# A cross-attention and routed FFN kernel on one core: K and Q kept per pair of heads, half-height passes side by side in row halves

## The chip, the core and the metric

The kernel runs on one core of a Trainium2 chip. The core has TensorE (PE, matmuls, with PEld for its weight loads), VectorE (DVE), ScalarE (ACT), GpSimd (POOL) and SyncE (SP, which issues most transfers). PE reads SBUF and writes PSUM, which has 8 banks of 512 fp32 columns in 128 partitions. The metric is the device time of one execution in microseconds; lower is better. The time of a kernel is the median of its runs.

## The reference

16 sequences of 100 rows and 256 channels attend to a context of 361 rows and 192 channels with 16 heads of 64 channels; then comes a feed-forward part with one shared expert and one of seven routed experts per row.

```python
x = x + _L0_xattn_ref(_layernorm(x), ctx_768, Wq, Wkv, Wproj, bproj)
#   q = x @ Wq;  k, v = split(y @ Wkv);  16 heads of 64
#   softmax(q k^T * 64**-0.5) v, then @ Wproj + bproj
x = x + _L0_ffn_ref(_layernorm(x), router_w, routing_bias, sw1, sw2, sw3, ew1, ew2, ew3)
#   shared = (silu(h @ sw1.T) * (h @ sw3.T)) @ sw2.T
#   the expert of the largest sigmoid(h @ router_w.T + bias), p its probability
#   0.5 / w * shared + p * expert(h) / w, with w = 0.5 + p
```

## The kernel before, in words

Each engine has its own instruction stream, and semaphores order them; the order on an engine is the one in which the code is written. To keep fp32 precision with the fast single-pass type fp32r, many operands are split into a high part (a copy into fp32r) and a low part (the rest), and a product is the sum of hi*lo, lo*hi and hi*hi.

**Projection of the context.** The 192 channels of the context y are 128 (part a) and 64 (part b). `ya_hi` and `ya_lo` are the parts of a. `yb_hl` holds the high part of b in partitions 0 to 63 and its low part in 64 to 127, and the weights of b are stored twice, so that one pass of 128 rows does two half-height products. K (`project_kq`, 128 channels of a head pair by 362 columns, line 547) and V (`project_v`, 121 rows of the context by 512 channels, line 558) take five passes each. The Q projection of the same head pair (line 549) is plain fp32 and lies in the same PSUM bank as K.

**Heads.** `kT` has 16 slots of 128 partitions, one per head: its high part in partitions 0 to 63, its low part in 64 to 127. ACT writes the high parts (line 812) and the scaled Q twice (`q_raw`, line 817, four copies), DVE the low parts of K (line 1005), POOL `q_hi` and `q_lo` (lines 453 and 455). The scores of a head are then two passes of 128 rows (line 616).

**The attention loop.** `each_step` runs 128 steps of a head pair, n = 0 to 127, eight to a batch (g = 0 to 7). In a step PE does: the scores of step n (616), the values product of step n-2 in 64-column halves (631), the output projection of n-3 (642), the transposes of the probabilities of n-1 (650), for g = 1 to 6 one tile of V of the next batch (558), for g = 7 transposes of x (594), for g = 0 the router's logits (600), and K and Q of the next batch (547, 549). The scores have one PSUM buffer of two banks, K/Q one bank, V one bank. On the other engines: DVE takes the row maximum (1035), ACT the exponentials (847), DVE the reciprocal (1040), POOL the scaling of the probabilities (468). Ahead of the loop PE projects all V tiles and K/Q pairs of batch 0 into several banks (lines 567 to 587).

**The routed tiles.** Behind the attention stage and the shared expert come up to 19 tiles of 128 rows, each of one expert (`routed`). Per tile PE transposes x (749), does the up product (771), the down product of the tile before (782), and the transposes of h (790). ACT rounds the next expert's up weights (917), DVE and POOL subtract the low parts (1245, 518), ACT does the silu (955, 956), DVE multiplies (1286, 1287). `meta` holds two numbers per row, its weight and its place; DVE copies them out of the tile (1236) and then from `meta_in` to `meta` (1284), and `finish` uses them.

## Time and profile before

| | |
|---|---|
| median of 3 runs | 925.9 us (925.48 to 926.18) |
| the profiled execution | 923.9 us, span 922.1 us |
| PE busy | 841.8 us, 91% of the span |
| DVE, ACT, POOL busy | 609.5, 597.8, 516.6 us |
| mean PE clock granted | 0.975 of full |

The page's forty slices and the timeline give the stages: the start up to 34.5 us, the attention loop to about 659 us, the shared expert to about 774 us, the routed tiles to the end. A matmul's end in these views is modelled and lies behind the start of the next, so the pace of PE is read from start to start. In the shapes, `64x362` is partitions by elements, and `64*100` for a matmul is rows by columns of the array. `[1.27 <-DVE hT L1287]` says that the engine was idle for 1.27 us before this and which instruction ended that.

### The profile page before, as it was taken

To read this page: it belongs to the slowest core of one execution; us is meant where nothing else is said; L and a number is where in the kernel's file an instruction comes from. 1 tells how busy PE (TensorE), PEld (TensorE's weight loads), DVE (VectorE), ACT (ScalarE), POOL (GpSimd) and SP (SyncE) were. 2 spreads that over 40 slices of the span, in tenths; PEclk is the share of its full clock that TensorE was granted. 3 is DMA by queue.
4 is the path that set the end of the run, shared out by engine and by line. 5 is a ranking of instruction groups with operands and counts; after the bars stand their busy time and mean duration, and the time that the engine had idled before them with its cause. 6 is when DMAs were issued, how large, how long until landed. Compare 5 with 4: busy or idle time off the path is not lost.

```text
span 922.1 us, 18136 instructions
## 1 busy us (share of the span) xinstructions
PE 841.8 (91%) x6110; PEld 728.8 (79%) x6111; DVE 609.5 (66%) x1205; ACT 597.8 (65%) x1710; POOL 516.6 (56%) x544
## 2 busy tenths in 40 slices
PE   7699999999999999999999999997869997988884
PEld 5688888888888888888888888886658886767673
DVE  3487766667676667767677666766566454787772
ACT  3887777777777787777777877785322233445442
POOL 3676666667566666666666666553362511455553
PEclk9899999999999999999999999998879999999998
DMA  8900000000000000000000000000061203711111
GB/s 265 290 18 2 17 2 17 7 13 16 0 16 0 16 16 0 16 0 16 16 0 16 0 0 0 1 1 1 15 277 36 83 25 129 310 22 33 20 25 16
DMA packets 17440, 40.39 MB, mean 44 GB/s; under 512 B 2322, under 2 KB 13338, under 8 KB 16122
## 3 DMA queue, kind: packets, MB, share of 16 engines
q1 hardware_dynamic: 13664, 35.82, 11.6%
q0 software_dynamic: 3184, 3.30, 2.0%
q10 hardware_dynamic: 554, 0.78, 0.3%
q8 instruction: 21, 0.34, 0.2%
q14 instruction: 17, 0.14, 0.1%
HBM read 32.06 MB, written 8.16 MB: 44 GB/s over the span
## 4 chain that ended last, share of the span: by engine, by line
PE 70%; ACT 12%; DVE 9%; issue 5%; DMA 1%; POOL 1%; ACTq 0%; DVEq 0%; POOLq 0%
PE ps L558 12%; PE ps L547 12%; PE ps L631 7%; PE ps L616 7%; PE ps L650 6%; PE ps L549 6%; PE ps L642 5%; PE ps L698 5%; ACT q_raw L817 4%; PE ps L771 4%; ACT kT L812 3%; PE ps L728 3%; PE ps L782 2%; DVE kT L1005 2%; PE ps L790 1%
## 5 line engine op out<-in xcount | busy, mean ns | idle before, releaser
L468 POOL TENSOR_TENSOR probs<-probs,rinv 100x722 f32<-100x722 f32 x128 | 178.2, 1392 | 57.9 <-DVE rinv L1040 57.6
L812 ACT ACTIVATE kT<-ps 64x362 fp32r<-64x362 f32 x256 | 120.0, 469 | 92.9 <-PE ps L549 91.2
L1005 DVE TENSOR_TENSOR kT<-ps,kT 64x362 fp32r<-64x362 f32 x256 | 136.6, 533 | 64.1 <-ACT q_raw L817 62.2
L1035 DVE TENSOR_REDUCE nmax<-ps 100x2 f32<-100x722 f32 x128 | 116.0, 907 | 91.1 <-PE ps L616 91.1
L453 POOL TENSOR_TENSOR q_hi<-q_raw,one 128x200 fp32r<-128x200 f32 x128 | 66.8, 522 | 167.9 <-ACT q_raw L817 167.8
L847 ACT ACTIVATE probs<-ps,nmax 100x361 f32<-100x361 f32 x256 | 142.1, 563 | 22.5 <-DVE nmax L1035 19.8
L817 ACT ACTIVATE q_raw<-ps 64x100 f32<-64x100 f32 x512 | 127.3, 249 | 5.9
L1051 DVE COPY pT<-ps 121x600 f32<-121x600 f32 x128 | 100.1, 782 | 5.7 <-PE ps L650 2.0
L650 PE MATMUL ps<-ident,probs 100*121 100x100 f32 x768 | 102.0, 269 | 0.0
L616 PE MATMUL ps<-kT,q_lo 128*100 128x362 f32 x256 | 93.0, 363 | 5.9 <-ACT probs L847 5.7
L631 PEld LDWEIGHTS ps<-pT,v_sb 121*64 121x64 f32 x1536 | 70.7, 138 | 34.6 <-issue 30.3
L631 PE MATMUL ps<-pT,v_sb 121*64 121x100 f32 x1536 | 95.8, 260 | 2.2 <-DVE o_lo L1055 2.0
L650 PEld LDWEIGHTS ps<-ident,probs 100*121 100x121 f32 x768 | 95.0, 189 | 0.5 <-POOL probs L468 0.4
L518 POOL TENSOR_TENSOR w_up_lo<-w_ex,w_up_hi 128x1408 fp32r<-128x1408 f32 x16 | 52.4, 3278 | 74.1 <-ACT w_up_hi L917 36.6
L455 POOL TENSOR_TENSOR q_lo<-q_raw,q_hi 128x200 fp32r<-128x200 f32 x128 | 78.9, 616 | 10.0
L616 PE MATMUL ps<-kT,q_hi 128*100 128x362 f32 x256 | 84.4, 330 | 0.0
L823 ACT ACTIVATE v_sb<-ps 121x512 f32<-121x512 f32 x96 | 57.6, 600 | 32.3 <-PE ps L558 32.3
L549 PE MATMUL ps<-xnT,wq_sb 128*128 (+1 forms) x512 | 75.1, 269 | 0.0
L549 PEld LDWEIGHTS ps<-xnT,wq_sb 128*128 128x128 f32 x512 | 74.2, 191 | 0.0
L547 PE MATMUL ps<-ya_hi,w_lo 128*128 128x362 f32 x128 | 45.8, 357 | 15.4 <-DVE kT L1005 14.5
L847 ACT ACTIVATION_READ_ACCUMULATOR probs<-ps,nmax 100x1 f32 x256 | 51.1, 200 | 0.0
L558 PE MATMUL ps<-w_hi,ya_lo 128*121 128x512 f32 x96 | 45.6, 475 | 4.1 <-POOL yb_hl L428 4.1
(167 smaller groups left out, 1944.7 us busy)
## 6 DMA issues: line engine op xcount, KB each, us to landing
w_ex<-experts SPq DMA_DIRECT2D x7, 2176.0 KB, 12.7
y_raw<-ylay SPq DMA_DIRECT2D x15, 364.0 KB, 3.1
xs_dram<-zeros SPq DMA_DIRECT2D x1, 2838.0 KB, 21.5
w_sh<-experts SPq DMA_DIRECT2D x1, 2176.0 KB, 12.7
xs<-xs_dram SPq DMA_DIRECT2D x16, 129.0 KB, 2.2
w_sh<-wkv SPq DMA_DIRECT2D x2, 1024.0 KB, 7.3
...
```

The source lines that it names most:

```text
L468: pool.tensor_tensor(probs[:, buf, :, 0:LKV], probs[:, buf, :, 0:LKV], rinv[:, buf, :].unsqueeze(2).broadcast_to([LQ, 2, LKV]), ALU.mult). ...
L547: pe.matmul(acc[:, 0:LKE], w[:, 0, a, cols], y[:, par, 0:LKE], start=i == 0, stop=i == 4)
L549: last = pe.matmul(acc[:, Q_AT:Q_AT + LQ], wq_sb[:, k, cols], xnT[:, k, bass.ds(b * LQ, LQ)], start=k == 0, stop=k == CC - 1)
L558: last = pe.matmul(acc[:KT, :], y[:, par, rows], w[:, 1, a, cols], start=m == 0, stop=m == 4)
L616: last = pe.matmul(ps_s[:LQ, h, 0:LKE], qq[:, 2 * g + h, :], kT[:, 2 * g + h, :], start=m == 0, stop=m == 1)
L631: last = pe.matmul(ps_o[64 * h:64 * h + 64, 0:LQ], v_sb[:, pv, j, cols], pT[:, buf, j, h, :], start=j == 0, stop=j == NKT - 1)
L650: last = pe.transpose(ps_t[:KT, h, j * LQ:(j + 1) * LQ], probs[:, 1 - buf, h, j * KT:(j + 1) * KT], ident[:LQ, :LQ])
L812: act.activation(kT[0:64, 2 * g + h, :], acc[64 * h:64 * h + 64, 0:LKE], ACT.Copy)
L817: last = act.activation(q_raw[64 * half:64 * half + 64, g % 2, h, :], acc[64 * h:64 * h + 64, Q_AT:Q_AT + LQ], ACT.Copy, scale=SCALE)
L847: last = act.activation(probs[:, buf, h, 0:LKV], ps_s[:LQ, h, 0:LKV], ACT.Exp, bias=nmax[:, buf, h:h + 1], scale=1.0, accum_out=rsum[:, bu ...
L1005: last = dve.tensor_tensor(kT[64:128, 2 * g + h, :], acc[64 * h:64 * h + 64, 0:LKE], kT[0:64, 2 * g + h, :].bitcast(F32), ALU.subtract)
L1035: dve.tensor_reduce(nmax[:, buf, :], ps_s[:LQ, :, 0:LKV], AX.X, ALU.max, negate=True).then_inc(nmax_ready, 1)
```

## The change

The context's part b is split into `yb_hh` (high part in both halves) and `yb_ll` (low part in both halves). In `w_lo` the part of b holds the high part of the weights in partitions 0 to 63, written by ACT, and the low part in 64 to 127. One full pass then gives hi*hi and lo*hi of b, and hi*lo is left as a pass of 64 rows: `finish_kq` in rows 0 to 63 and `finish_v` in rows 64 to 127, each accumulating onto its bank. In the loop V's finish is put behind the K passes, directly ahead of K's. `kT_hi` and `kT_lo` hold both heads of a pair in one slot, one in each row half, as do `q_hi` and `q_lo`; the scores are three products per head, each of 64 rows, the two heads in turn. ACT, DVE and POOL handle both heads in one instruction. In the routed tiles the copy `meta <- meta_in` goes from DVE to ACT, with its waits, ahead of the silu.

The diff, cut to its core:

```diff
-        yb_hl = sb("yb_hl", [128, 2, LKA], F32R)
-
-        kT = sb("kT", [128, H, LKE], F32R)
-        q_hi = sb("q_hi", [128, H, LQ], F32R)
-        q_lo = sb("q_lo", [128, H, LQ], F32R)
+        yb_hh = sb("yb_hh", [128, 2, LKA], F32R)
+        yb_ll = sb("yb_ll", [128, 2, LKA], F32R)
+
+        kT_hi = sb("kT_hi", [128, PAIRS, LKE], F32R)
+        kT_lo = sb("kT_lo", [128, PAIRS, LKE], F32R)
+        q_hi = sb("q_hi", [128, PAIRS, LQ], F32R)
+        q_lo = sb("q_lo", [128, PAIRS, LQ], F32R)
+        sb("between", [128, 2 * PAIRS * LQ - 2 * LKA])
...
                 if i == 1:
-                    pool.tensor_tensor(yb_hl[:, par, :], y_raw[:, par, 1, :], one[:].broadcast_to([128, LKA]), ALU.mult).then_inc(y_step, 1)
+                    pool.tensor_tensor(yb_hh[:, par, :], y_raw[:, par, 1, :], one[:].broadcast_to([128, LKA]), ALU.mult).then_inc(y_step, 1)
                 if i == 2:
...
                     pool.wait_ge(y_step, 2 * b + 2)
-                    pool.tensor_tensor(yb_hl[64:128, par, :], y_raw[64:128, par, 1, :], yb_hl[64:128, par, :].bitcast(F32), ALU.subtract).then_inc(y_split, 1)
+                    pool.tensor_tensor(yb_ll[:, par, :], y_raw[:, par, 1, :], yb_hh[:, par, :].bitcast(F32), ALU.subtract).then_inc(y_split, 1)
                     pool.wait_ge(y_split, b + 1)
...
-                pair = slice(2 * g, 2 * g + 2)
                 pool.wait_ge(kq_hi_ready, n1)
-                pool.tensor_tensor(q_hi[:, pair, :], q_raw[:, g % 2], one[:].unsqueeze(2).broadcast_to([128, 2, LQ]), ALU.mult).then_inc(q_hi_ready, 1)
+                pool.tensor_tensor(q_hi[:, g, :], q_raw[:, g % 2], one[:].broadcast_to([128, LQ]), ALU.mult).then_inc(q_hi_ready, 1)
                 pool.wait_ge(q_hi_ready, n1)
-                pool.tensor_tensor(q_lo[:, pair, :], q_raw[:, g % 2], q_hi[:, pair, :].bitcast(F32), ALU.subtract).then_inc(q_ready, 1)
+                pool.tensor_tensor(q_lo[:, g, :], q_raw[:, g % 2], q_hi[:, g, :].bitcast(F32), ALU.subtract).then_inc(q_ready, 1)
...
                 cols = slice(g * 128, (g + 1) * 128)
-                parts = ((w_lo, 0, ya_hi), (w_hi, 0, ya_lo), (w_lo, 1, yb_hl), (w_hi, 1, yb_hl), (w_hi, 0, ya_hi))
+                parts = ((w_lo, 0, ya_hi), (w_hi, 0, ya_lo), (w_lo, 1, yb_hh), (w_hi, 0, ya_hi))
+                for k in range(CC):
+                    pe.matmul(acc[:, Q_AT:Q_AT + LQ], wq_sb[:, k, cols], xnT[:, k, bass.ds(b * LQ, LQ)], start=k == 0, stop=k == CC - 1)
                 for i, (w, a, y) in enumerate(parts):
-                    pe.matmul(acc[:, 0:LKE], w[:, 0, a, cols], y[:, par, 0:LKE], start=i == 0, stop=i == 4)
-                for k in range(CC):
-                    last = pe.matmul(acc[:, Q_AT:Q_AT + LQ], wq_sb[:, k, cols], xnT[:, k, bass.ds(b * LQ, LQ)], start=k == 0, stop=k == CC - 1)
-                last.then_inc(kq_in_psum, 1)
+                    pe.matmul(acc[:, 0:LKE], w[:, 0, a, cols], y[:, par, 0:LKE], start=i == 0, stop=False)
+
+            def finish_kq(g, par, acc=ps_kq):
+
+                cols = slice(g * 128, (g + 1) * 128)
+                pe.matmul(acc[:, 0:LKE], w_hi[0:64, 0, 1, cols], yb_ll[0:64, par, 0:LKE], start=False, stop=True).then_inc(kq_in_psum, 1)
...
                 rows, cols = slice(j * KT, (j + 1) * KT), slice(512 * half, 512 * half + 512)
-                parts = ((ya_lo, w_hi, 0), (ya_hi, w_lo, 0), (yb_hl, w_lo, 1), (yb_hl, w_hi, 1), (ya_hi, w_hi, 0))
+                parts = ((ya_lo, w_hi, 0), (ya_hi, w_lo, 0), (yb_hh, w_lo, 1), (ya_hi, w_hi, 0))
                 for m, (y, w, a) in enumerate(parts):
-                    last = pe.matmul(acc[:KT, :], y[:, par, rows], w[:, 1, a, cols], start=m == 0, stop=m == 4)
-                last.then_inc(v_in_psum, 1)
+                    pe.matmul(acc[:KT, :], y[:, par, rows], w[:, 1, a, cols], start=m == 0, stop=False)
+
+            def finish_v(i, par, acc=ps_v):
+
+                j, half = i % NKT, i // NKT
+                rows, cols = slice(j * KT, (j + 1) * KT), slice(512 * half, 512 * half + 512)
+                pe.matmul(acc[:KT, :], yb_ll[64:128, par, rows], w_hi[64:128, 1, 1, cols], start=False, stop=True).then_inc(v_in_psum, 1)
...
                     pe.wait_ge(q_ready, n + 1)
-                    for h in range(2):
-                        for m, qq in enumerate((q_lo, q_hi)):
-                            last = pe.matmul(ps_s[:LQ, h, 0:LKE], qq[:, 2 * g + h, :], kT[:, 2 * g + h, :], start=m == 0, stop=m == 1)
+                    for m, (qq, kk) in enumerate(((q_lo, kT_hi), (q_hi, kT_lo), (q_hi, kT_hi))):
+                        for h in range(2):
+                            rows = slice(64 * h, 64 * h + 64)
+                            last = pe.matmul(ps_s[:LQ, h, 0:LKE], qq[rows, g, :], kk[rows, g, :], start=m == 0, stop=m == 2)
                     last.then_inc(scores_ready, 1)
...
                     project_kq(b + 1, g, 1 - par)
+                    if 1 <= g < 1 + VU:
+                        finish_v(g - 1, 1 - par)
+                    finish_kq(g, 1 - par)
...
                 cols = slice(512 * half, 512 * half + 512)
+                act.activation(w_lo[0:64, 1, 1, cols], w_raw[0:64, 1, 1, cols], ACT.Copy)
                 act.activation(w_hi[:, 1, :, cols], w_raw[:, 1, :, cols], ACT.Copy).then_inc(w_rounded, 1)
             act.wait_ge(ld_wkv[0], 16)
+            act.activation(w_lo[0:64, 0, 1], w_raw[0:64, 0, 1], ACT.Copy)
             act.activation(w_hi[:, 0], w_raw[:, 0], ACT.Copy).then_inc(w_rounded, 1)
...
                 act.wait_ge(kq_in_psum, n1)
-                for h in range(2):
-                    act.activation(kT[0:64, 2 * g + h, :], acc[64 * h:64 * h + 64, 0:LKE], ACT.Copy)
+                act.activation(kT_hi[:, g, :], acc[:, 0:LKE], ACT.Copy)
                 if not (isinstance(n1, int) and n1 < 3):
                     act.wait_ge(q_ready, n1 - 2)
-                for h in range(2):
-                    for half in range(2):
-                        last = act.activation(q_raw[64 * half:64 * half + 64, g % 2, h, :], acc[64 * h:64 * h + 64, Q_AT:Q_AT + LQ], ACT.Copy, scale=SCALE)
-                last.then_inc(kq_hi_ready, 1)
+                act.activation(q_raw[:, g % 2, :], acc[:, Q_AT:Q_AT + LQ], ACT.Copy, scale=SCALE).then_inc(kq_hi_ready, 1)
...
                     act.wait_ge(rh_ready, t)
+                act.wait_ge(xsT_ready, t + 1)
+                if past(t, 1):
+                    act.wait_ge(ry_ready, t - 1)
+                act.activation(meta[:, par, :], meta_in[:, par, :], ACT.Copy)
                 act.activation(silu[:, 0:IM], ps_flat[:, 0:IM], ACT.Silu)
...
                 dve.wait_ge(w_rounded, half + 1)
-                dve.tensor_tensor(w_lo[:, 1, :, cols], w_raw[:, 1, :, cols], w_hi[:, 1, :, cols].bitcast(F32), ALU.subtract).then_inc(w_split, 1)
+                dve.tensor_tensor(w_lo[:, 1, 0, cols], w_raw[:, 1, 0, cols], w_hi[:, 1, 0, cols].bitcast(F32), ALU.subtract)
+                dve.tensor_tensor(w_lo[64:128, 1, 1, cols], w_raw[64:128, 1, 1, cols], w_hi[64:128, 1, 1, cols].bitcast(F32), ALU.subtract).then_inc(w_split, 1)
...
                 dve.wait_ge(kq_hi_ready, n1)
-                for h in range(2):
-                    last = dve.tensor_tensor(kT[64:128, 2 * g + h, :], acc[64 * h:64 * h + 64, 0:LKE], kT[0:64, 2 * g + h, :].bitcast(F32), ALU.subtract)
-                last.then_inc(kq_lo_ready, 1)
+                dve.tensor_tensor(kT_lo[:, g, :], acc[:, 0:LKE], kT_hi[:, g, :].bitcast(F32), ALU.subtract).then_inc(kq_lo_ready, 1)
...
-                dve.wait_ge(xsT_ready, t + 1)
-                if past(t, 1):
-                    dve.wait_ge(ry_ready, t - 1)
-                dve.tensor_copy(meta[:, par, :], meta_in[:, par, :])
                 dve.wait_ge(rsilu_ready, t + 1)
```

On PE, in a step of the attention loop with a V tile (g = 1 to 6), from V to the next scores. Before:

```order
L558 MATMUL ps<-w_hi,yb_hl 121x512
L558 MATMUL ps<-w_hi,ya_hi 121x512
L547 MATMUL ps<-ya_hi,w_lo 128x362
L547 MATMUL ps<-ya_lo,w_hi 128x362
L547 MATMUL ps<-yb_hl,w_lo 128x362
L547 MATMUL ps<-yb_hl,w_hi 128x362
L547 MATMUL ps<-ya_hi,w_hi 128x362
L549 MATMUL ps<-xnT,wq_sb 128x100 x2
L616 MATMUL ps<-kT,q_lo 100x362
L616 MATMUL ps<-kT,q_hi 100x362
L616 MATMUL ps<-kT,q_lo 100x362
L616 MATMUL ps<-kT,q_hi 100x362
```

After:

```order
L564 MATMUL ps<-w_hi,ya_hi 121x512
L549 MATMUL ps<-xnT,wq_sb 128x100 x2
L551 MATMUL ps<-ya_hi,w_lo 128x362
L551 MATMUL ps<-ya_lo,w_hi 128x362
L551 MATMUL ps<-yb_hh,w_lo 128x362
L551 MATMUL ps<-ya_hi,w_hi 128x362
L570 MATMUL ps<-w_hi,yb_ll 121x512
L556 MATMUL ps<-yb_ll,w_hi 128x362
L630 MATMUL ps<-kT_hi,q_lo 100x362 x2
L630 MATMUL ps<-kT_lo,q_hi 100x362 x2
L630 MATMUL ps<-kT_hi,q_hi 100x362 x2
```

Of V the last one or two passes are shown. V and K have four full passes each at their places, Q's projection has moved ahead of K's, and the two passes on `yb_ll` (L570 is `finish_v`, L556 `finish_kq`) now stand directly ahead of the scores, which are six of half height.

On ACT, in the same steps, from the output of a head pair to the next. Before:

```order
L852 ACTIVATE o_hi<-ps 128x100
L822 REGISTER_ALU
L823 ACTIVATE v_sb<-ps 121x512
L810 REGISTER_ALU
L812 ACTIVATE kT<-ps 64x362 x2
L817 ACTIVATE q_raw<-ps 64x100 x4
L845 REGISTER_ALU
L847 ACTIVATE probs,rsum<-ps,nmax 100x361 x2
```

After:

```order
L867 ACTIVATE o_hi<-ps 128x100
L837 REGISTER_ALU
L838 ACTIVATE v_sb<-ps 121x512
L829 REGISTER_ALU
L830 ACTIVATE kT_hi<-ps 128x362
L833 ACTIVATE q_raw<-ps 128x100
L860 REGISTER_ALU
L862 ACTIVATE probs,rsum<-ps,nmax 100x361 x2
```

The two copies to kT and the four to `q_raw` have become one each.

On DVE, in a routed tile, from the low part of the weights to `finish`. Before:

```order
L1245 TENSOR_TENSOR w_up_lo<-w_ex,w_up_hi 128x1408
L1284 COPY meta<-meta_in 128x2
L1286 TENSOR_TENSOR hT<-silu,ps 128x640
L1287 TENSOR_TENSOR hT<-silu,ps 128x64
L1263 REGISTER_ALU
L1264 TENSOR_SCALAR idx_f<-meta 128x1
L1265 TENSOR_SCALAR y_out<-ps,meta 128x256
L1267 SCALAR_TENSOR_TENSOR idx<-meta,idx_f 128x1
```

After:

```order
L1264 TENSOR_TENSOR w_up_lo<-w_ex,w_up_hi 128x1408
L1301 TENSOR_TENSOR hT<-silu,ps 128x640
L1302 TENSOR_TENSOR hT<-silu,ps 128x64
L1282 REGISTER_ALU
L1283 TENSOR_SCALAR idx_f<-meta 128x1
L1284 TENSOR_SCALAR y_out<-ps,meta 128x256
L1286 SCALAR_TENSOR_TENSOR idx<-meta,idx_f 128x1
```

Nothing stands between the subtraction and the product hT now. On ACT, at the same place. Before:

```order
L917 ACTIVATE w_up_hi<-w_ex 128x1408
L917 ISA
L917 ACTIVATE w_up_hi<-w_ex 128x1408
L955 ACTIVATE silu<-ps 128x640
L956 ACTIVATE silu<-ps 128x64
```

After:

```order
L932 ACTIVATE w_up_hi<-w_ex 128x1408
L932 ISA
L932 ACTIVATE w_up_hi<-w_ex 128x1408
L973 ACTIVATE meta<-meta_in 128x2
L974 ACTIVATE silu<-ps 128x640
L975 ACTIVATE silu<-ps 128x64
```

The copy stands between the rounding of the next weights and the silu.

## Rows read from the trace of the kernel before

**Rows 1.** The page, the chain that ended last, its shares by engine.

```profile
PE 70%; ACT 12%; DVE 9%; issue 5%; DMA 1%; POOL 1%; ACTq 0%; DVEq 0%; POOLq 0%
```

**Rows 2.** Timeline of PE, one step: start us, us, engine, line, operation, shape.

```profile
302.68 0.39 PE L616 MATMUL ps<-kT,q_lo 128*100 128x362 f32 x1
...
303.07 0.33 PE L616 MATMUL ps<-kT,q_lo 128*100 128x362 f32 x1
303.23 0.32 PE L616 MATMUL ps<-kT,q_hi 128*100 128x362 f32 x1
303.48 0.74 PE L631 MATMUL ps<-pT,v_sb 121*64 121x100 f32 x12
304.15 0.36 PE L642 MATMUL ps<-wp_hi,o_lo 128*100 128x256 f32 x1
...
305.92 0.40 PE L558 MATMUL ps<-w_hi,yb_hl 128*121 128x512 f32 x1
306.15 0.39 PE L558 MATMUL ps<-w_hi,ya_hi 128*121 128x512 f32 x1
...
307.58 0.39 PE L616 MATMUL ps<-kT,q_lo 128*100 128x362 f32 x1
```

**Rows 3.** Timeline of PE where it goes from 128 to 64 rows.

```profile
726.06 0.28 PE L728 MATMUL ps<-w_hi,h_hi 128*100 128x256 f32 x1
726.27 0.36 PE L728 MATMUL ps<-w_hi,h_lo 64*100 64x256 f32 x1
726.47 0.28 PE L728 MATMUL ps<-w_lo,h_hi 64*100 64x256 f32 x1
726.59 0.27 PE L728 MATMUL ps<-w_hi,h_hi 64*100 64x256 f32 x1
```

**Rows 4.** Timeline of PE, steps 7 and 0 of a batch, with idle time.

```profile
311.00 0.43 PE L547 MATMUL ps<-ya_hi,w_lo 128*128 128x362 f32 x1 [0.38 <-DVE kT L1005]
...
315.42 0.52 PE L600 MATMUL ps<-router_sb,x1T 128*100 128x7 f32 x4 [0.41 <-ACT xnT L837]
```

**Rows 5.** Groups, 100 to 600 us: count, busy us, mean ns, idle.

```profile
L1005 DVE TENSOR_TENSOR kT<-ps,kT 64x362 fp32r<-64x362 f32 x206 | 109.9, 533 | 46.3 <-ACT q_raw L817 44.9
L817 ACT ACTIVATE q_raw<-ps 64x100 f32<-64x100 f32 x412 | 102.4, 249 | 4.8
L812 ACT ACTIVATE kT<-ps 64x362 fp32r<-64x362 f32 x206 | 96.5, 469 | 78.2 <-PE ps L549 77.0
```

**Rows 6.** Timeline of PE, end of the prologue.

```profile
41.31 0.64 PE L547 MATMUL ps<-ya_hi,w_lo 128*128 128x362 f32 x1 [5.97 <-DVE kT L1005]
```

**Rows 7.** Stretches: us, busy PE, PEld, DVE, ACT, POOL, PE clock, DMA.

```profile
41.30:48.86 7.56, 7.55 (x33) 6.87 (x34) 3.45 (x7) 5.87 (x16) 2.86 (x5) 0.65 0.28 101
```

**Rows 8.** Timeline of one routed tile, from the down product on.

```profile
832.71 3.33 POOL L518 TENSOR_TENSOR w_up_lo<-w_ex,w_up_hi 128x1408 fp32r<-128x1408 f32 x1 [1.78 <-ACT w_up_hi L917]
832.76 2.95 PE L782 MATMUL ps<-w_ex,hT 128*128 x12
832.93 3.13 DVE L1284 COPY meta<-meta_in 128x2 f32<-128x2 f32 x1
...
836.97 0.87 PE L790 MATMUL ps<-ident,hT 128*128 128x128 f32 x6 [1.27 <-DVE hT L1287]
```

**Rows 9.** The same timeline of a later routed tile.

```profile
895.48 2.95 PE L782 MATMUL ps<-w_ex,hT 128*128 x12
...
896.53 0.82 DVE L1286 TENSOR_TENSOR hT<-silu,ps 128x640 f32<-128x640 f32 x1 [0.74 <-ACT silu L956]
896.74 3.17 POOL L518 TENSOR_TENSOR w_up_lo<-w_ex,w_up_hi 128x1408 fp32r<-128x1408 f32 x1 [3.09 <-DMA out<-y_out,idx]
...
898.36 0.87 PE L790 MATMUL ps<-ident,hT 128*128 128x128 f32 x6
```

**Rows 10.** Line 1284: duration ns min, median, max; first, last start.

```profile
L1284 DVE COPY meta<-meta_in x15: 157/3131/3139, 776.9 to 903.7; 128x2 f32<-128x2 f32 x15
```

**Rows 11.** Groups, 786 to 922 us: busy us, mean ns, idle, releaser.

```profile
L790 PE MATMUL ps<-ident,hT 128*128 128x128 f32 x84 | 12.2, 282 | 13.4 <-DVE hT L1287 13.4
```

More of the change, by code:

```diff
@@ L156, in build @@
         x1T = sb("x1T", [128, CC, LQ])
-        q_raw = sb("q_raw", [128, 2, 2, LQ])
+        q_raw = sb("q_raw", [128, 2, LQ])
         zeros = sb("zeros", [128, XW])
@@ L572, in _ @@
                 project_v(i, 0, ps[:, V_BANKS[i % len(V_BANKS)], :])
+                finish_v(i, 0, ps[:, V_BANKS[i % len(V_BANKS)], :])
             pe.wait_ge(ld_id, 16)
@@ L587, in _ @@
                 project_kq(0, g, 0, ps[:, KQ_BANKS[g % len(KQ_BANKS)], :])
+                finish_kq(g, 0, ps[:, KQ_BANKS[g % len(KQ_BANKS)], :])
             pe.wait_ge(v_ready, VU)
@@ L995, in _ @@
             dve.wait_ge(w_rounded, 3)
-            dve.tensor_tensor(w_lo[:, 0], w_raw[:, 0], w_hi[:, 0].bitcast(F32), ALU.subtract).then_inc(w_split, 1)
+            dve.tensor_tensor(w_lo[:, 0, 0], w_raw[:, 0, 0], w_hi[:, 0, 0].bitcast(F32), ALU.subtract)
+            dve.tensor_tensor(w_lo[64:128, 0, 1], w_raw[64:128, 0, 1], w_hi[64:128, 0, 1].bitcast(F32), ALU.subtract).then_inc(w_split, 1)
             dve.wait_ge(rstd_ready, 1)
```

## The prediction, made before the changed kernel was run

> **What bounds the kernel now.** I read the page's chain first: TensorE (PE) carries 70% of it and no transfer carries more than 1% [rows 1], so the question is how many microseconds of PE's own queue the change takes out, and which waits of PE it ends. Next the timeline of PE over one step of the attention loop. The loop has 128 steps (16 batches of 8 head pairs). A step in which values of the next batch are projected (g = 1 to 6) lasts 307.58 - 302.68 = 4.90 us, and in it every group of matmuls starts where the last one leaves off: such a step is bound by PE's queue [rows 2]. A full-height pass over 362 columns costs 303.23 - 303.07 = 0.16 us (I use 0.165), one over 512 columns 306.15 - 305.92 = 0.23 us [rows 2]. In steps g = 7 and g = 0 PE waits, once for DVE's kT and once for ACT's xnT [rows 4]. In the last stage (routed tiles) PE stands idle once a tile for DVE's product hT [rows 8, 11]. So there are three terms: pass counts, waits at batch edges and at the start, and one wait per routed tile.
>
> **Edit 1, the passes.** A step with V loses one V pass (0.23), one K pass (0.165) and, if two row halves really run side by side, a fourth of the scores: four passes of 128 rows become three pairs of 64-row passes (0.165 less). It gains the pair finish_v and finish_kq; side by side that pair costs what its longer member costs, 0.23. And it gains one change of PE's shape. Before, a step goes to 64-column tiles and back; after, it goes to 64 rows before the finish, stays there through the scores, goes to 64 columns for the values, and back: one change more.
>
> Do two tiles of the array run side by side here? Line 631 shows it for columns: twelve fp32 passes of 100 columns take 304.15 - 303.48 = 0.67 us with the change back included [rows 2]. Line 782's twelve fp32 passes of 256 columns at full width take 2.95 us [rows 8], 0.25 each, so about 0.10 per 100 columns; one after the other, line 631 would need 1.15 us. Its two column halves do overlap. For row halves no row exists, so the bounds are 0 (fully beside each other) and 0.165 us more for each pair (one after the other); I take 0, since the column case is the nearest and runs paired.
>
> What does a change of shape cost? Line 728 goes from 128 to 64 rows: the step to the first 64-row pass is 726.27 - 726.06 = 0.21 us and to the second 0.20 us, against 0.12 us between the second and third [rows 3]. That is 0.09 + 0.08 = 0.17 us. Going to 64 columns costs 303.48 - 303.23 = 0.25 us against 0.16, 0.09 us before anything else [rows 2]. The weights of the finish have 121 and 128 columns instead of 100, so I take 0.185. Bounds: 0 (all hidden) and 0.27 (a second weight load shown too).
> A V step changes by -0.23 - 0.165 - 0.165 + 0.23 + 0.185 = -0.145 us. There are 15 x 6 = 90 of them: **-13.0 us** (bounds -30 and -5).
>
> **Edit 2, the split of K and Q.** Per head pair ACT did two kT copies of 469 ns and four q_raw copies of 249 ns, 1.93 us; now one of each kind over 128 rows, 0.72 us. DVE did two subtractions of 533 ns, now one; POOL's two are halved in columns [rows 5]. In a V step nobody waits for this, so it is worth nothing there. The ready signals of V and K now both come at the end of the step: ACT then has V's copy, one instruction of 512 columns, to do as well before the next exponentials, less than the 1.2 us that it saves; and these exponentials wait for DVE's maximum anyway. That slack is the cover; without it the later signal would cost the length of that copy, some 0.6 us a step.
> At batch edges it counts. PE waits 0.38 us for kT at g = 7 and 0.41 us for xnT at g = 0 [rows 4]; these idle times are reckoned from a modelled end, which lies 0.33 - 0.16 = 0.17 us behind the next start [rows 2], so the wait in the queue is about 0.55 and 0.58 us. ACT reaches xnT 1.2 us earlier and DVE kT 1.7 us earlier, so both waits go. The pass count of these steps: K still has five (four and the half alone), scores -0.165, one change of shape +0.185, so +0.02. What is late next is DVE at g = 6 and 7: it normalises two blocks of x while POOL works, and its maximum then comes late; I leave 0.1 us of wait. Sum per edge step 0.02 - 0.57 + 0.1 = -0.45, times 29 (15 of g = 7, 14 of g = 0), -13.1; with the last step of that kind **-13.6 us** (bounds -17 and 0).
>
> **Edit 3, the start.** Before the loop PE projects six V tiles and eight K/Q pairs into several banks. The pairs go at ACT's pace, 8 x 1.93 = 15.4 us; afterwards at PE's: 1.20 us (from 306.15 + 0.23 to 307.58 [rows 2]) plus two changes of shape, 1.54, times 8 = 12.3 us: -3.1. The V tiles gain two changes each, 6 x 0.34 = +2.0. After the last pair ACT and DVE need 0.72 + 0.53 instead of 1.93 + 1.07 us [rows 5]: -1.75. Then PE's idle of 5.97 us before the next projection [rows 6] falls to about 1.5. Behind that idle the clock stands at 0.65 of full over 7.56 us [rows 7], that is mostly at 1.2 GHz; with so short a pause I expect most of it at 2.4 GHz and count 1.6 us back. ACT's three extra copies (w_lo's upper halves) lie beside the loads and POOL's split of y. Sum -3.1 + 2.0 - 1.75 - 1.6 = **-4.5 us** (bounds -8 and +1). The last eight steps go at the pace of the softmax and of the split of shared weights: nothing.
>
> **Edit 4, meta goes from DVE to ACT.** This looks like a detail and is the largest term. The copy is of two columns, yet it takes 3131 ns in the median and 157 at least [rows 10]. It starts at 832.93 and ends at 836.06, just as POOL's w_up_lo ends at 832.71 + 3.33 = 836.04 [rows 8]: the copy is held until POOL is done. Behind it in DVE's queue stands the product hT (line 1286), for which PE's transposes wait 1.27 us [rows 8]. In a later tile the copy is over before POOL starts; there hT runs from 896.53, POOL from 896.74, and hT still takes 0.82 us, so hT itself isn't held by POOL; the transposes start 898.36 - 895.48 = 2.88 us after the down product, where the held tile has 836.97 - 832.76 = 4.21 [rows 8, 9]. On ACT the copy stands ahead of the silu and costs at most what a copy of 100 columns does, 0.25 us [rows 5]; hT ends at 897.35 in the later tile, 1.0 us ahead of the transposes [rows 9], so that is covered. Next late is POOL's w_up_lo for the next up product: it ends at 836.04, and transposes at 836.97 - 1.27 = 835.70 that last 0.87 us [rows 8] want it at 836.57, 0.5 us later. The timeline has 12 held tiles of 15; 12 x 1.27 = 15.2, and the group's idle of 13.4 us [rows 11] is the lower count. I take **-15.2 us** (bounds -16 and 0).
> The Trainium skill, "SBUF — State Buffer", "Who interferes with whom", says that a DVE copy in a two-port mode and a GpSimd instruction exclude each other for a whole instruction, and that a DVE instruction with at most one SBUF input outside these modes does not contend. By that rule hT, with one input in PSUM, is free of POOL, and the trace agrees (0.82 us beside POOL, [rows 9]).
>
> **Sum.** The profiled execution took 923.9 us (span 922.1), 2.0 under the median of 925.9. 13.0 + 13.6 + 4.5 + 15.2 = 46.3; 923.9 - 46.3 = 877.6, and in terms of the median **879.6 us**.
>
> **Rivals.**
> A, *row halves run one after the other*: the change doesn't do what it says. Each score pair costs 0.165 more, and the finish of K another 0.165. V steps 4 x 0.165 x 90 = 59, edge steps 3 x 0.165 x 29 = 14: 879.6 + 73.8 = 953.4 us, **slower**. It decides from the point where 46.3 / 73.8 = 63% of the overlap is lost. Against it: the paired columns [rows 2]. Chance 0.07.
> B, *weight loads show in row mode*: two matmuls keep both row halves busy, so a load for the next pass has no free half. Price 0.20 - 0.12 = 0.08 us [rows 3] at three score pairs and the finish, 0.32 x 119 = 38: 917.7 us. Against it: the third 64-row pass follows the second on the same rows after 0.12 us, as at full height [rows 3]. Chance 0.06.
> The Trainium skill, "TensorE: Matmul & The Clock Gate", "The mechanism", says that LDWEIGHTS overlaps matmuls in flight only where the row group differs. Taken at its word it is rival B; the trace here disagrees, by that 0.12 us.
> C, *the edges keep their waits*: DVE, late from the normalisation, sets kT and the maximum as before. Then 13.6 comes back: 893.2 us. Chance 0.10.
> D, *the routed tiles keep their wait*: POOL's split or the copy in front of the silu takes DVE's place. 879.6 + 15.2 = 894.8 us. Chance 0.07.
> The forecast as summed has 0.70, with its own range 867 to 892 (mostly the change of shape).
>
> **Numbers.** 865 to 899 takes in the forecast with its bounds, C and D, and leaves out A and B. Faster by over 0.2% (a measurement of this kernel tells no less from no change): all but A, 0.92; within 0.2% 0.01; slower 0.07.
>
> **What would show it.** Right: a V step of about 4.75 us; matmuls of the scores in pairs that start within a few ns, and pairs 0.165 us apart; finish_v and finish_kq starting together; no DVE or ACT releaser before PE at g = 7 and 0, steps of about 4.3 us there; ACT's meta copy near 0.2 us, and about 2.9 us from down product to transposes. Wrong: score passes all 0.165 us apart (A), 0.25 us between pairs (B), idle on PE named kT, xnT or o_lo at the edges (C), on hT or w_up_lo in the tiles (D). Were the change of shape dearer than 0.33 us, the V steps would gain nothing and the time would be near 893.

## The result, and the profile after

The changed kernel takes **880.5 us** (878.19 to 885.42, 4 runs) beside 926.0 us (925.48 to 927.9) for the kernel before on the same chip: ratio 0.951, 95% interval 0.946 to 0.956. The prediction was 879.6 us. The profiled execution took 882.4 us (span 880.6), 41.5 less than the profiled execution before. A second series of the same kernel (run e8_after_again) gave 878.4 us.

The page after: busy times, and the shares of the chain that ended last ([rows 1] before).

```profile
PE 834.3 (95%) x6366; PEld 696.6 (79%) x6367; DVE 487.6 (55%) x1065; ACT 422.9 (48%) x1216; POOL 465.0 (53%) x544
...
PE 87%; DVE 5%; ACT 3%; DMA 2%; issue 1%; POOL 1%; POOLq 0%; DVEq 0%
```

PE's busy time fell by 7.5 us only, its share of the chain rose from 70% to 87%: most of the gain is waits. DVE has 122 us less to do, ACT 175 us; their shares of the chain fell from 9% and 12% to 5% and 3%.

**A step with V.** The timeline of PE ([rows 2] before).

```profile
277.97 0.32 PE L551 MATMUL ps<-ya_hi,w_hi 128*128 128x362 f32 x1
278.22 0.49 PE L570 MATMUL ps<-w_hi,yb_ll 64*121 64x512 f32 x1
278.22 0.43 PE L556 MATMUL ps<-yb_ll,w_hi 64*128 64x362 f32 x1
278.50 0.38 PE L630 MATMUL ps<-kT_hi,q_lo 64*100 64x362 f32 x2
278.66 0.38 PE L630 MATMUL ps<-kT_lo,q_hi 64*100 64x362 f32 x2
278.82 0.38 PE L630 MATMUL ps<-kT_hi,q_hi 64*100 64x362 f32 x2
279.13 0.73 PE L645 MATMUL ps<-pT,v_sb 121*64 121x100 f32 x12
...
282.99 0.49 PE L570 MATMUL ps<-w_hi,yb_ll 64*121 64x512 f32 x1
```

The two finishes start together, the scores go in pairs (x2) 0.16 us apart, and the step lasts 282.99 - 278.22 = 4.77 us (4.78 in the mean of steps 8 to 119, where it was 4.90). Within a pair the second pass starts 0.056 us behind the first, since the half of V's 512 columns is through its finish later, after 0.33 us, than the half of K's, after 0.27. So the change of shape costs 0.25 where 0.165 was (to 64 rows) and 0.33 behind V's finish where 0.23 was expected: 0.185 together. From the later half's last pass to the 64-column tiles it is 0.25 us, as before.

**Steps g = 7 and g = 0.** The same view ([rows 4] before); line 645, before the change line 631, opens the values product of each step. First the kernel before:

```profile
308.39 0.74 PE L631 MATMUL ps<-pT,v_sb 121*64 121x100 f32 x12
...
313.12 0.74 PE L631 MATMUL ps<-pT,v_sb 121*64 121x100 f32 x12
...
317.88 0.31 PE L631 MATMUL ps<-pT,v_sb 121*64 121x100 f32 x2
```

After:

```profile
293.45 0.74 PE L645 MATMUL ps<-pT,v_sb 121*64 121x100 f32 x12
...
297.60 0.74 PE L645 MATMUL ps<-pT,v_sb 121*64 121x100 f32 x12
...
300.89 0.43 PE L556 MATMUL ps<-yb_ll,w_hi 64*128 64x362 f32 x1
300.89 0.40 PE L630 MATMUL ps<-kT_hi,q_lo 64*100 64x362 f32 x1
...
301.49 0.33 PE L630 MATMUL ps<-kT_hi,q_hi 64*100 64x362 f32 x1
301.75 0.74 PE L645 MATMUL ps<-pT,v_sb 121*64 121x100 f32 x12
```

From values to values both steps last 4.15 us; before it was 4.73 and 4.76. No row of these steps after has idle time. At 300.89 K's finish, which has no V beside it here, has the second head's first score pass of the next step beside it. It still takes a turn of its own: rows 0 to 63 do the finish and the first head's three passes, four in all, and the last of them stands alone at 301.49.

**The start.** PE's last wait before the loop runs ([rows 6] before), and the stretch behind the first scores ([rows 7] before; columns as there).

```profile
38.16 0.66 PE L549 MATMUL ps<-xnT,wq_sb 128*128 128x100 f32 x4 [0.86 <-DVE kT_lo L1025]
```

```profile
36.50:48.60 12.10, 10.27 (x60) 7.91 (x60) 6.01 (x9) 5.38 (x16) 5.60 (x8) 0.72 0.66 172
```

The wait of 5.97 us has become 0.86 us and the projection behind it starts 3.15 us earlier, but the clock is still partly at 1.2 GHz: 0.72 in this stretch, and 0.76 over 36 to 50 us in both kernels.

**A routed tile** ([rows 8, 9] before), and the two groups ([rows 10, 11]).

```profile
792.46 3.32 POOL L520 TENSOR_TENSOR w_up_lo<-w_ex,w_up_hi 128x1408 fp32r<-128x1408 f32 x1 [1.52 <-ACT w_up_hi L932]
792.53 2.94 PE L799 MATMUL ps<-w_ex,hT 128*128 x12
792.72 0.20 ACT L973 ACTIVATE meta<-meta_in 128x2 f32<-128x2 f32 x1 [0.46 <-PE ps L788]
...
793.67 0.82 DVE L1301 TENSOR_TENSOR hT<-silu,ps 128x640 f32<-128x640 f32 x1 [0.91 <-ACT silu L975]
...
795.40 0.88 PE L807 MATMUL ps<-ident,hT 128*128 128x128 f32 x6
...
800.15 2.95 PE L799 MATMUL ps<-w_ex,hT 128*128 x12
```

```profile
L807 PE MATMUL ps<-ident,hT 128*128 128x128 f32 x75 | 11.5, 284 | 2.0 <-DVE hT L1302 2.0
...
L973 ACT ACTIVATE meta<-meta_in 128x2 f32<-128x2 f32 x15 | 3.0, 203 | 21.1 <-PE ps L788 21.1
```

Beside the same POOL instruction the copy now takes 0.20 us on ACT; the transposes follow the down product after 2.87 us and wait for nothing. The 2.0 us of the group are the first tile's, which [rows 11] leaves out; behind it the 13.4 us have become 0. A tile takes 800.15 - 792.53 = 7.62 us.

**From the last step to the first tile** something goes the other way. Two stretches of the kernel before, then the two that answer to them after, then the same two of the second series.

```profile
623.00:655.00 32.00, 24.66 (x186) 20.16 (x186) 21.03 (x40) 15.77 (x47) 12.25 (x12) 0.83 0.00 1
655.00:692.00 37.00, 26.20 (x145) 23.83 (x144) 22.54 (x45) 12.43 (x26) 18.22 (x11) 0.78 0.45 182
```

```profile
592.00:625.00 33.00, 26.26 (x216) 20.55 (x214) 22.51 (x43) 14.47 (x44) 12.90 (x12) 0.78 0.00 1
625.00:665.00 40.00, 29.64 (x143) 27.32 (x142) 21.36 (x42) 13.16 (x27) 17.78 (x10) 0.71 0.41 168
```

```profile
592.00:625.00 33.00, 28.97 (x216) 22.89 (x216) 22.57 (x44) 14.49 (x44) 13.07 (x12) 0.67 0.00 1
625.00:665.00 40.00, 27.01 (x167) 24.60 (x164) 25.22 (x55) 14.46 (x29) 17.78 (x10) 0.84 0.41 168
```

Here PE is at 1.2 GHz for part of the time in all three executions, and not for the same part. PE's longest waits between 590 and 770 us after (us in total, times, longest):

```profile
PE ps L757 <- DVE onehot L1194: 5.3, 1, 5.3
...
PE ps L607 <- DVE xn L1008: 4.3, 1, 4.3
```

The table holds the stages by the starts of the first scores of steps 8, 120 and 127, of the first up product and of PE's last pass, in the timelines. Behind that pass 10.5 us are left before and 10.7 after. The prediction is spread over the stages by where its 90 + 30 steps lie.

| stage, us | before | after | after, second series | change (second) | predicted |
|---|---|---|---|---|---|
| start to step 8 | 79.1 | 75.3 | 75.6 | -3.9 (-3.5) | -5.8 |
| steps 8 to 119 | 544.1 | 517.2 | 517.2 | -26.9 (-26.9) | -24.8 |
| steps 120 to 126 | 30.9 | 30.2 | 30.2 | -0.7 (-0.7) | -0.5 |
| step 127 to the first up product | 120.5 | 124.1 | 119.8 | +3.7 (-0.7) | 0 |
| routed tiles | 137.0 | 123.2 | 123.3 | -13.8 (-13.7) | -15.2 |
| sum | | | | -41.6 (-45.5) | -46.3 |

### The profile page after: what moved, and what is told of

Read it like the earlier page. It is cut to its first block, busy times and chain, and to the rows that moved or that the text cites. A ratio compares the mean times of both kernels' runs of the same rounds, so it can differ in the third digit from the quotient of the medians.

```text
span 880.6 us, 18015 instructions
## 1 busy us (share of the span) xinstructions
PE 834.3 (95%) x6366; PEld 696.6 (79%) x6367; DVE 487.6 (55%) x1065; ACT 422.9 (48%) x1216; POOL 465.0 (53%) x544
## 3 DMA queue, kind: packets, MB, share of 16 engines
q1 hardware_dynamic: 13664, 35.82, 12.2%
## 4 chain that ended last, share of the span: by engine, by line
PE 87%; DVE 5%; ACT 3%; DMA 2%; issue 1%; POOL 1%; POOLq 0%; DVEq 0%
PE ps L564 11%; PE ps L551 10%; PE ps L645 9%; PE ps L664 9%; PE ps L630 7%; PE ps L656 7%; PE ps L549 6%; PE ps L788 6%; PE ps L715 5%; PE ps L799 4%; PE ps L570 4%; PE ps L745 3%; PE ps L556 1%; ACT probs L862 1%; PE ps L807 1%
## 5 line engine op out<-in xcount | busy, mean ns | idle before, releaser
L455 POOL TENSOR_TENSOR q_hi<-q_raw,one 128x100 fp32r<-128x100 f32 x128 | 45.2, 353 | 100.1 <-ACT q_raw L833 100.0
L830 ACT ACTIVATE kT_hi<-ps 128x362 fp32r<-128x362 f32 x128 | 60.0, 469 | 47.9 <-PE ps L556 47.9
L1059 DVE RECIPROCAL rinv<-rsum 100x2 f32<-100x2 f32 x128 | 21.3, 166 | 109.2 <-ACT probs L862 109.2
L1025 DVE TENSOR_TENSOR kT_lo<-ps,kT_hi 128x362 fp32r<-128x362 f32 x128 | 67.3, 526 | 13.5 <-ACT q_raw L833 13.5
L630 PE MATMUL ps<-kT_hi,q_lo 64*100 64x362 f32 x256 | 55.9, 344 | 5.4 <-ACT probs L862 5.3
L457 POOL TENSOR_TENSOR q_lo<-q_raw,q_hi 128x100 fp32r<-128x100 f32 x128 | 50.8, 397 | 10.0
L556 PE MATMUL ps<-yb_ll,w_hi 64*128 64x362 f32 x128 | 55.0, 430 | 0.0
L551 PE MATMUL ps<-ya_hi,w_lo 128*128 128x362 f32 x128 | 53.2, 415 | 0.0
L630 PE MATMUL ps<-kT_hi,q_hi 64*100 64x362 f32 x256 | 53.0, 329 | 0.0
L630 PE MATMUL ps<-kT_lo,q_hi 64*100 64x362 f32 x256 | 52.7, 328 | 0.0
```

Source lines behind the costliest of these rows:

```text
L551: pe.matmul(acc[:, 0:LKE], w[:, 0, a, cols], y[:, par, 0:LKE], start=i == 0, stop=False)
L556: pe.matmul(acc[:, 0:LKE], w_hi[0:64, 0, 1, cols], yb_ll[0:64, par, 0:LKE], start=False, stop=True).then_inc(kq_in_psum, 1)
L630: last = pe.matmul(ps_s[:LQ, h, 0:LKE], qq[rows, g, :], kk[rows, g, :], start=m == 0, stop=m == 2)
L1025: dve.tensor_tensor(kT_lo[:, g, :], acc[:, 0:LKE], kT_hi[:, g, :].bitcast(F32), ALU.subtract).then_inc(kq_lo_ready, 1)
```

## The experiments

"Before" on these chips was 924.4 to 925.6 us; ratios are against it.

**e1_meta_on_dve: the after kernel, meta back on DVE.**

```diff
-                act.activation(meta[:, par, :], meta_in[:, par, :], ACT.Copy)
+                dve.tensor_copy(meta[:, par, :], meta_in[:, par, :])
```

> The changed kernel with the copy of meta back on VectorE. Theory (the copy of two columns is held by GpSimd's subtraction and holds the product hT behind it): the tiles go back from a period of about 7.65 to 8.95 us, 12 of them, so about 14 us more than the changed kernel, 895 us; the copy has a median near 3.1 us. Rival (the tiles got faster because something else in the change freed them): the time stays at 880 us.

892.2 us, ratio 0.965 (0.962 to 0.967), beside 878.5 us for e3 below, which moves nothing and ran on the same chip: **+13.7 us**. The two groups of this run:

```profile
L1299 DVE COPY meta<-meta_in 128x2 f32<-128x2 f32 x15 | 38.1, 2541 | 1.1 <-issue 1.1
L807 PE MATMUL ps<-ident,hT 128*128 128x128 f32 x75 | 11.5, 284 | 15.7 <-DVE hT L1302 15.7
```

The idle time before the transposes is back: 15.7 against 2.0 us, 13.7 between them.

**e2_before_meta_act: the before kernel with that one change.**

> The kernel before with only the copy of meta moved to ScalarE. Theory: about 14 us less than before, 912 us, with 2.9 us from the down product to the transposes of hT. Rival (the wait of the tiles moves on to the silu or to GpSimd's w_up_lo): 926 us, with idle time of TensorE under another name.

913.5 us (910.3 to 914.4), ratio 0.988 (0.985 to 0.990), -10.9 us. From the first up product to PE's last pass it takes 123.5 us instead of 137.0: -13.5 us there, in the profiled execution, which is the one of 910.3 us at a mean clock of 0.972. The other three had 0.968 to 0.970 and 912.9 to 914.4 us, while six of the seven executions of before had 0.971 to 0.975; where they stood at 1.2 GHz is not shown, for want of their traces.

**e3_scores_by_head: the scores written in head by head.**

```diff
-                    for m, (qq, kk) in enumerate(((q_lo, kT_hi), (q_hi, kT_lo), (q_hi, kT_hi))):
-                        for h in range(2):
+                    for h in range(2):
+                        for m, (qq, kk) in enumerate(((q_lo, kT_hi), (q_hi, kT_lo), (q_hi, kT_hi))):
```

> The changed kernel with the six half-height score passes in another order: the three of one head, then the three of the other, so that only the third and fourth are neighbours in different row halves. Theory (two passes overlap only when they are next to each other in the queue and lie in different halves): five slots of 0.165 us instead of three, 0.33 us more a step, over 120 steps 40 us: 920 us. Rival 1 (each half is fed on its own, whatever the order): 880 us. Rival 2 (no overlap at all, and the saving lies elsewhere): also 880 us, with all six starts 0.165 us apart already in the changed kernel.

878.5 us, ratio 0.949 (0.947 to 0.952): no difference to the kernel after. PE's timeline:

```profile
278.90 0.38 PE L630 MATMUL ps<-kT_hi,q_lo 64*100 64x362 f32 x2
279.07 0.38 PE L630 MATMUL ps<-kT_lo,q_hi 64*100 64x362 f32 x2
279.23 0.38 PE L630 MATMUL ps<-kT_hi,q_hi 64*100 64x362 f32 x2
```

The program now has three passes of rows 0 to 63 in a row and then three of rows 64 to 127, and they still run in pairs. That neighbours in the program must be in different halves, my theory for this run, fell.

**e4_heads_only: the before kernel with the heads' new layout and paired scores; projections in five full passes, meta on DVE.**

> The kernel before with only the heads changed: K and Q of a pair in one slot, scores in row halves, one copy instead of two and four on ScalarE, one subtraction on VectorE; projections of K and V in five full passes and the copy of meta on VectorE as before. Theory (in steps with V the pass saved is paid for by the change of shape, the gain lies at the batch edges and at the start): V steps 4.9 us as before, steps 7 and 0 of a batch 0.55 and 0.63 us shorter, 17 us, and 4 to 6 us at the start: 904 us. Rival (the pass saved is the gain): 0.165 us in each of 128 steps, 21 us, V steps 4.74 us.

896.7 us, ratio 0.969 (0.967 to 0.972), **-27.7 us**, 7 more than expected. V steps last 4.90 us, as before: the pass that the pairs save pays for the change of shape. Steps 7 and 0 of a batch, the edge steps, last 4.09 and 4.11 us, and step 8 starts at 71.1 us, 8 us earlier than before; behind the first scores the clock is full here (1.00 over 40 to 50 us).

**e5_finish_apart: V's finish directly behind V's passes.**

```diff
                     project_v(g - 1, 1 - par)
+                    finish_v(g - 1, 1 - par)
...
-                    if 1 <= g < 1 + VU:
-                        finish_v(g - 1, 1 - par)
```

> The kernel after, but the half-height pass of V stands directly behind V's four full passes, so in the loop it has no half-height pass of K beside it, and the array goes to 64 rows, back to 128 and to 64 again. Theory (a change of shape costs about 0.19 us, and the pair costs what its longer member costs): a V step gains K's half pass alone, 0.165, and two changes, 0.38, together 0.54 us; 90 steps, +49 us, about 928 us, which is as slow as the kernel before. Rival (changes of shape are nearly free, and only passes count): +0.165 x 90 = +15, about 894 us. A V step of the trace would last 5.3 us by the first and 4.95 us by the second.

930.0 us, ratio 1.005 (1.003 to 1.007): the whole gain is gone. Its timeline:

```profile
299.68 0.40 PE L564 MATMUL ps<-w_hi,ya_hi 128*121 128x512 f32 x1
300.00 0.49 PE L570 MATMUL ps<-w_hi,yb_ll 64*121 64x512 f32 x1
300.42 0.69 PE L549 MATMUL ps<-xnT,wq_sb 128*128 x4
300.89 0.41 PE L551 MATMUL ps<-ya_hi,w_lo 128*128 128x362 f32 x1
...
305.01 0.39 PE L564 MATMUL ps<-w_hi,ya_hi 128*121 128x512 f32 x1
```

A V step lasts 305.01 - 299.68 = 5.33 us, +0.56; the loop from step 8 to 119 takes 564.2 us, +47.1. From V's last full pass to Q's first it is 300.42 - 299.68 = 0.74 us, where the kernel after needs one pass, 0.23: 0.51 more. Q's four passes take 0.47 instead of 0.36 us behind the change back: 0.11 more. So V's finish costs its pass, 0.23, and two changes of shape, 0.39. K's finish keeps its turn in rows 0 to 63, as in step g = 0 above: from it to the values product it is 0.86 us, against 0.91 from the pair of finishes in the kernel after. 0.62 - 0.05 = 0.57 us, as measured, and the sum is the expected one: one pass of K more instead of the pair, and two changes.

**e9_one_half: both heads' scores from rows 0 to 63.** The second head's scores are then those of the first head's rows.

```diff
-                            rows = slice(64 * h, 64 * h + 64)
+                            rows = slice(0, 64)
```

> The kernel after, but both heads' score passes read rows 0 to 63, so the second head's scores are computed from the first head's rows and no other half can work beside them. It prices the overlap. Theory (the pair costs what one pass costs): six passes follow one another at about 0.16 us instead of three pairs at 0.16, +0.48 us a step; 119 steps that PE's queue bounds, +57 us, about 936 us; V steps of 5.25 us. Rival (the halves overlap only in part, or the load of the next weights is what shows): the passes stand less than 0.12 us or over 0.2 us apart, and the time is below 920 or above 950 us.

945.5 us, ratio 1.020 (1.016 to 1.024). PE's timeline:

```profile
299.71 0.48 PE L630 MATMUL ps<-kT_hi,q_lo 64*100 64x362 f32 x2
300.03 0.48 PE L630 MATMUL ps<-kT_lo,q_hi 64*100 64x362 f32 x2
...
300.78 0.74 PE L645 MATMUL ps<-pT,v_sb 121*64 121x100 f32 x12
```

Two passes now take 0.32 us, 0.16 each; the overlap was whole. Steps 8 to 119 take 568.1 us, +50.9, 0.455 a step against the 0.48 expected. The loop gains 6 us less than the 57 expected, and the total is still 9 us above the 936 expected, for another reason: other scores send rows to other experts, and the last stage has 16 tiles instead of 15 (132.2 instead of 123.2 us).

**e7_heads_and_meta: e4 with meta on ACT**, that is, the kernel after without the half-height finish.

> The kernel before with the new layout of the heads (paired scores in row halves) and meta on ACT; the projections of K and V keep five full passes each. What it lacks beside the kernel after is the half-height finish. Theory: V steps of 4.90 us instead of 4.78 (90 x 0.12 = +11), but a start that is 3 to 4 us shorter, since the K/Q pairs and V tiles ahead of the loop have no change of shape: +4 to +8 against the kernel after, 883 to 887 us. Rival: the finish gives its full 0.145 us and the start is no shorter, +13, 892 us. Third: the finish gives nothing in sum, 879 us.

884.2 us, ratio 0.956 (0.954 to 0.959), beside 878.4 us for the kernel after: the finish is worth 5.8 us. In the loop it gives 9.2 us (526.4 against 517.2 for steps 8 to 119); at the start it takes 4.4 us (step 8 starts at 71.15 us without it, at 75.6 with it). These 4.4 us are not the passes' price alone: over 40 to 50 us the clock is 1.00 without the finish and 0.83 with it, and e10 below, with the finish and a full clock, starts step 8 at 71.3.

**e6_warm_tail: matmuls that nobody reads, where PE waits in the tail.**

```diff
+            def keep_warm(count, bank=6):
+                for i in range(count):
+                    pe.matmul(ps[:, bank, 0:128], ident[:], ident[:], start=True, stop=True)
...
+                    if static(it) and STEPS - PAIRS + 1 <= n < STEPS:
+                        keep_warm(6)
...
+            keep_warm(14)
             pe.wait_ge(logit_ready, B - 1)
...
+                        keep_warm(20)
                         pe.wait_ge(onehot_ready, 1)
```

> The kernel after with matmuls added whose results nobody reads (ident by ident, 128 columns, into a bank that is free then): six in each of the last seven steps of attention, 14 ahead of the wait for the last token tiles, 20 ahead of the one-hot product. Theory: the 3.7 us that the kernel after loses between step 127 and the first routed tile, and most of its spread from run to run, are TensorE at 1.2 GHz behind its waits there. Kept busy, it shows a higher granted clock between 590 and 665 us, and the time falls by 3 to 6 us, to 874 to 877 us. Rival (the clock follows something else, or the added matmuls stand in the way of real ones as much as they give): 879 us or more, up to 884. It leaves no work out.

874.6 us (872.8 to 876.1), ratio 0.945 (0.943 to 0.947), 3.8 us less than e8 on the same chip. The stretches:

```profile
592.00:625.00 33.00, 29.49 (x299) 25.33 (x298) 21.86 (x43) 15.43 (x47) 12.37 (x10) 1.00 0.00 1
625.00:665.00 40.00, 33.59 (x233) 31.41 (x232) 28.25 (x60) 11.99 (x22) 16.28 (x9) 0.96 0.41 168
```

**e8_after_again: the kernel after, unchanged, beside them.**

> The kernel after, unchanged, beside the three others on the same chip: 878 to 881 us, with single executions between 876 and 886 by how long TensorE stands at 1.2 GHz around 600 to 665 us. The profiled execution shows V steps of 4.78 us as before, whatever the clock there.

878.4 us (877.3 to 882.4), ratio 0.950 (0.947 to 0.952). Its step 127 lies 119.8 us ahead of the first up product, 4.4 less than in the first profile, with the same instructions. What differs in the stretches is the clock behind step 127 (0.84 against 0.71 over 625 to 665 us), so the +3.7 us there belong to one execution. Over the whole kernel it is the same: the four executions of the first series took 878.2 and 878.5 us at a mean clock of 0.970, 882.4 at 0.965 and 885.4 at 0.961.

**e10_warm_all: more of the same, also at the start and ahead of the first tile.**

```diff
-WARM_UP = 11
+WARM_UP = 15
...
+            for i in range(4):
+                pe.matmul(ps[:, 6, 0:128], ident[:], ident[:], start=True, stop=True)
             pe.wait_ge(w_split, 3)
...
+                    if static(t) and t == 0:
+                        keep_warm(9, 7)
                     pe.wait_ge(rh_ready, t + 1)
```

> The kernel after with the added matmuls of the run before last (tail steps, last token tiles, one-hot), more of them at the two waits (18 and 32), four more in the warm-up at the start and four ahead of the K/Q pairs, and nine ahead of the first routed tile's transposes. Theory: what is left of TensorE's time at 1.2 GHz (around 42 us, 650 us and 745 us) goes too; 871 to 874 us against 874.5. Rival: the longer series delay real matmuls as much as they give, 874 to 877 us.

**871.1 us** (869.3 to 873.1), ratio 0.941 (0.939 to 0.944). Both stretches (592 to 625 and 625 to 665 us) now have a clock of 1.00. The mean clock is 0.995, against 0.967 in e8. Step 8 starts at 71.3 instead of 75.6 us, the first up product follows step 127 after 117.1 instead of 119.8, the tiles take 121.0 instead of 123.3.

**e11_warm_before: the matmuls of e6 in the kernel before.**

> The kernel before with the same matmuls added as in the first such run (six in each of the last seven steps, 14 and 20 at the two waits). Theory: the clock's share of the tail is no property of the change; the kernel before gains from them as well, some 2 to 4 us, 921 to 923 us. Rival: only the kernel after waits long enough there for it to matter, 925 us or more.

923.4 us (921.9 to 924.1), ratio 0.997 (0.995 to 0.998), -2.2 us. So the clock's share is no property of the change, though the kernel after gains more from it.

**e12_full_start: e10, and full-height finishes ahead of the loop.**

```diff
+            for lo in range(0, LKA, LKA // 2):
+                pool.tensor_tensor(yb_ll[:, 0, lo:lo + LKA // 2], zeros[:, 0:LKA // 2], one[:].broadcast_to([128, LKA // 2]), ALU.mult)
...
-                finish_v(i, 0, ps[:, V_BANKS[i % len(V_BANKS)], :])
+                finish_v(i, 0, ps[:, V_BANKS[i % len(V_BANKS)], :], slice(0, 128))
...
-                finish_kq(g, 0, ps[:, KQ_BANKS[g % len(KQ_BANKS)], :])
+                finish_kq(g, 0, ps[:, KQ_BANKS[g % len(KQ_BANKS)], :], slice(0, 128))
```

> The kernel of the last run with added matmuls (871.1 us), with one thing more: for batch 0 the lower halves of yb_ll are zero, so that ahead of the loop V and K are finished with passes over all 128 rows and the array doesn't change its shape there. In the loop nothing differs. Theory (ahead of the loop each finish pays two changes of shape and has no partner): a V tile costs 1.15 instead of 1.53 us and a K/Q pair about 1.2 instead of 1.66 us; 6 x 0.38 + 8 x 0.45 = 5.9 us less of TensorE's queue, of which the waits for xnT and for DVE's split of the weights give back a part: step 8 comes 3 to 5 us earlier, 866 to 868 us. Rival (ahead of the loop the transfers and the split of the weights set the pace): 870 to 872 us.

870.0 us (869.8 to 871.8), ratio 0.940 (0.938 to 0.942): not told apart from e10, the rival holds. First a K/Q pair of e10, from Q's projection to the next one's, then a V tile, PE's wait and a K/Q pair of e12:

```profile
25.34 0.69 PE L549 MATMUL ps<-xnT,wq_sb 128*128 128x100 f32 x4
...
27.01 0.69 PE L549 MATMUL ps<-xnT,wq_sb 128*128 128x100 f32 x4
```

```profile
12.16 0.39 PE L573 MATMUL ps<-w_hi,yb_ll 128*121 128x512 f32 x1
...
13.32 0.39 PE L573 MATMUL ps<-w_hi,yb_ll 128*121 128x512 f32 x1
...
20.30 0.53 PE L593 MATMUL ps<-ident,xn 100*128 100x100 f32 x4 [1.91 <-DVE xn L1024]
...
27.02 0.58 PE L552 MATMUL ps<-xnT,wq_sb 128*128 128x100 f32 x4
...
28.30 0.59 PE L552 MATMUL ps<-xnT,wq_sb 128*128 128x100 f32 x4
```

The passes do what they should: a K/Q pair takes 1.28 instead of 1.67 us, a V tile 1.16 instead of 1.53, which is the plainest price of a change of shape, 0.38 / 2 = 0.19 us. But the V tiles' gain ends in a wait for DVE's xn, 1.91 us, and behind it the clock is at 1.2 GHz again for a while (0.83 over 20 to 30 us). Step 8 starts 1.4 us earlier instead of 3 to 5, and the tiles took 1.5 us more in this execution.

## Why the prediction came out right, and where it didn't

- **Passes, -0.145 us a V step.** Right in kind and nearly in size: 4.90 to 4.78, -0.12. The change of shape, taken as 0.185, is 0.185 in the step shown and 0.19 by e5 and e12. Over steps 8 to 119 that is 84 x -0.12 = -10 instead of -12.2.
- **Full overlap of row halves** (bounds 0 to 0.165 a pair, 0 taken). Shown: pairs start together, and without the other half the loop takes 51 us more (e9).
- **Edges, -0.45 a step.** The step that was mis-sized is "I leave 0.1 us of wait": no wait is left, and the two steps give -0.58 and -0.61 (4.73 and 4.76 to 4.15). Over 28 steps some -17 instead of -12.6. Of the 0.15 us a step that this is too small, 0.1 is that wait. The waits that went have the expected 0.55 and 0.58, so the other 0.05 lies in the passes, -0.03 where +0.02 was summed. It is not K's finish, which takes the turn that the sum gave it; with a full pass in its place the steps are shorter still (4.09 and 4.11, e4). Whether the change of shape or another pass is cheaper there stays open.
- **The start, -4.5.** The sum without the clock holds, its working doesn't. "The pairs go at ACT's pace" holds for PE's last three pairs only, 2.0 us each: it ran ahead into four banks, with 1.27 us a pair at first, and issued all eight in 12.0 us, from 22.44 to the first scores at 34.46, and ACT's backlog was paid in the 5.97 us of [rows 6]. After, the pairs take 12.9 us (1.66 each at first, where 1.54 was expected), the first scores come 1.9 us later, and the wait is 5.1 shorter: -3.15 for the projection behind it, where -3.1 + 2.0 - 1.75 = -2.85 was predicted. The step that failed is "count 1.6 us back" for the clock: it came to 0.76 over 36 to 50 us before and after, nothing was given back, and from the projection of batch 1 to step 8 only 0.7 us were gained, where 1.6 and the 1.3 of the steps themselves were predicted. With PE kept busy the clock stayed full there and over the V tiles ahead of it (0.57 in e8 over 12 to 20 us), and step 8 came 4.3 us earlier (e10 against e8).
- **Meta, -15.2.** Right in kind, 10% too large: 13.5 to 13.8 us in the stage of the tiles (after, e2) and 13.7 in the total (e1). I multiplied one tile's wait by 12 and called the group's 13.4 us [rows 11] the lower count; it was the right one. By the Trainium skill, "SBUF — State Buffer", "Who interferes with whom", ACT waits for nobody at SBUF, so POOL should not hold the copy there; the trace agrees, 203 ns in the mean of 15.
- **Tail and shared expert, nothing.** The missed term. Where PE waits, for up to 5.3 us at a time, the clock falls to 1.2 GHz, and the work behind the waits runs slowly: in the first profile +3.7 us, in the second -0.7. The kernel before has it too (0.83 and 0.78 in its two stretches), and matmuls in the waits take it away (e6 and e10; in the kernel before 2.2 us, e11).
- **The rivals.** A fell by the pairs, priced by e9. B fell: pairs follow one another after 0.16 us with every load in time. The Trainium skill, "TensorE: Matmul & The Clock Gate", "The mechanism", says that weight loads overlap matmuls in flight only where the row group differs. By that rule loads would show there; the trace disagrees, with 0.16 us from pass to pass in each half. C and D fell by the absence of waits at the edges and in the tiles.

That 879.6 and 880.5 lie so close is partly luck: against the second series the edges came out too small by 4, and passes, meta and start too large by 2, 1.5 and 2. The clock moved single executions by more than the 0.9 us between them.

The parts by experiment: heads -27.7 (e4), meta about -12.5 more (e7 against e4), the half-height finish -5.8 (after against e7); together -46.0, beside the -46.8 of e8; e4 and e7 ran on different chips.
